# Weight loads three blocks ahead, a repeated tail in the routed rows and a later first split in a fused transformer layer

## What was changed

A routed row becomes 256 + 2 columns: its 192 values, columns 128 to 191 once more, then destination and weight. In the expert stage each half of a block's rows is then turned by two transposes of 128 columns; before it took one of 128, one of 64, and one ordinary matmul of 64 against the identity. GpSimd issues the up weights of block n+3 once the up products of block n+1 are done and before it scatters block n; one load fewer is issued in all. The first expert's split moves from step p = 0 of the first sequence to step p = 4 (NPAIR is 6).

```diff
-NBLK_LOADED = NBLK + 2
+NBLK_LOADED = NBLK + 1
-ROW = D + 2
+XW = 2 * P
+ROW = XW + 2
...
-            pool.wait_ge(b_h, 3)
-            load_weights(2, 0)
+            for u in range(2):
+                pool.wait_ge(b_h, 3 * u + 3)
+                load_weights(u + 2, u)
             pool.wait_ge(h_out, 16)
             scatter_results(0, 0)
-            with pool.Fori(0, NBLK // 2) as i:
+
+            def scatter_next(n, i, u):
+                pool.wait_ge(b_scat[1 - u], 32 * i + 32)
+                pool.sem_inc(y_free[1 - u], 1)
+                scatter_results(n, u)
+
+            with pool.Fori(0, NBLK // 2 - 1) as i:
                 for k in range(2):
                     n, u = 2 * i + 1 + k, 1 - k
-                    pool.wait_ge(b_h, 3 * n + 3)
+                    pool.wait_ge(b_h, 3 * n + 6)
                     pool.nop(nofuse=True)
-                    load_weights(n + 2, u)
-                    pool.wait_ge(b_scat[1 - u], 32 * i + 32)
-                    pool.sem_inc(y_free[1 - u], 1)
-                    scatter_results(n, u)
+                    load_weights(n + 3, 1 - u)
+                    scatter_next(n, i, u)
+            scatter_next(NBLK - 2, NBLK // 2 - 1, 1)
+            scatter_next(NBLK - 1, NBLK // 2 - 1, 0)
...
                 for j in range(2):
-                    pe.transpose(XB[:, j * P:(j + 1) * P], xr[u][:, j, 0:P], ident[:])
-                    pe.transpose(XB[0:64, BR + j * P:BR + (j + 1) * P], xr[u][:, j, P:D], ident[:])
-                    last = pe.matmul(XB[64:P, BR + j * P:BR + (j + 1) * P], xr[u][:, j, P:D], ident[:], start=True, stop=True)
+                    for kt in range(2):
+                        last = pe.transpose(XB[:, kt * BR + j * P:kt * BR + (j + 1) * P], xr[u][:, j, kt * P:(kt + 1) * P], ident[:])
...
-                act.activation(rows[1][:, :, 0:D], rows[0][:, :, 0:D], ACT.Copy).then_inc(r_copy, 1)
+                act.activation(rows[1][:, :, 0:XW], rows[0][:, :, 0:XW], ACT.Copy).then_inc(r_copy, 1)
...
+                    if first and p == NPAIR - 2:
+                        expert_high(b)
                     if p == 0:
-                        expert_high(b)
                         if not first:
+                            expert_high(b)
...
-                    last = dve.tensor_scalar(rows[0][:, m, 0:D], h_flat[:, bass.ds(t * D, D)], mv2[:, m, 0:1], rs[:, 1, m:m + 1],
-                                             ALU.subtract, ALU.mult)
+                    for to, first, width in ((0, 0, D), (D, P, XW - D)):
+                        last = dve.tensor_scalar(rows[0][:, m, to:to + width], h_flat[:, bass.ds(t * D + first, width)], mv2[:, m, 0:1],
+                                                 rs[:, 1, m:m + 1], ALU.subtract, ALU.mult)
...
+                    if first and p == NPAIR - 2:
+                        for part in range(3):
+                            expert_low(b, part)
...
-                        else:
-                            for part in range(3):
-                                expert_low(b, part)
```

More of the change, by code:

```diff
@@ L1221, in route_weights @@
                 step(dve.reciprocal(wts[:, 0, :], wts[:, 0, :]), r)
-                dve.tensor_copy(rows[0][:, :, D + 1], wts[:, 0, :])
-                dve.tensor_tensor(rows[1][:, :, D + 1], wts[:, 1, :], wts[:, 0, :], ALU.mult)
+                dve.tensor_copy(rows[0][:, :, XW + 1], wts[:, 0, :])
+                dve.tensor_tensor(rows[1][:, :, XW + 1], wts[:, 1, :], wts[:, 0, :], ALU.mult)
                 for c in range(2):
-                    dve.tensor_copy(rows[c][:, :, D].bitcast(I32), dest[:, c, bass.ds(r * MT, MT)])
+                    dve.tensor_copy(rows[c][:, :, XW].bitcast(I32), dest[:, c, bass.ds(r * MT, MT)])
             def row_max(b, p, m):
@@ L1426, in address_copy @@
                 dve.wait_ge(b_load[u], 16 * i + 16)
-                dve.tensor_copy(dst_next[u][:].bitcast(I32), xr[u][:, :, D:ROW].bitcast(I32)).then_inc(b_addr, 1)
+                dve.tensor_copy(dst_next[u][:].bitcast(I32), xr[u][:, :, XW:ROW].bitcast(I32)).then_inc(b_addr, 1)
             def hidden_low(n, u):
@@ L1483, in shape_constants @@
     pads = np.zeros((P, 2, ROW), np.float32)
-    pads[:, :, D] = (NTOK + P * np.arange(2)[None, :] + p[:, None]).astype(np.int32).view(np.float32)
+    pads[:, :, XW] = (NTOK + P * np.arange(2)[None, :] + p[:, None]).astype(np.int32).view(np.float32)
     return {
```

## The program it belongs to

```python
h = concatenate([tokenizer(x), txt], axis=1)               # 8 x 384 x 192
h = h + attention(layernorm(h))                            # 12 heads of 64
xf = layernorm(h).reshape(3072, 192)
topk_vals, topk_idx = top_k(xf @ Wr.T, 2)                  # 8 experts
routing_weights = softmax(topk_vals)
hid = gelu(einsum('th,efh->etf', xf, Wi) + bi)             # 768 hidden columns
expert_out = einsum('etf,ehf->eth', hid, Wo) + bo
h = h + sum over the two chosen experts of routing_weight * expert_out
```

## Where the time went without the edit

| | before |
|---|---|
| time, median of 3 runs | 996.67 us (995.75 to 1002.36) |
| profiled execution: its own time | 1005.71 us |
| profiled execution: span of the trace | 1003.8 us |
| TensorE (PE) busy | 848.6 us, 85% of the span |
| VectorE (DVE) busy | 608.5 us, 61% |
| ScalarE (ACT) busy | 510.0 us, 51% |
| GpSimd (POOL) busy | 357.0 us, 36% |
| mean granted TensorE clock | 0.94 of full speed |
| chain that ended last: share of waits for the up weights | 10% |

### Profiler output for the unedited kernel

The page is one execution under the profiler, slowest core; times in us unless marked ns, Lnnn a source line. Parts: engine busy times, 40 slices in busy tenths (PEclk is TensorE's granted clock), DMA queues, the critical chain, the costliest instruction groups (busy, mean ns, idle before and its releaser), DMA issues.

```text
span 1003.8 us, 19385 instructions
## 1 busy us (share of the span) xinstructions
PE 848.6 (85%) x5580; PEld 685.6 (68%) x5581; DVE 608.5 (61%) x1594; ACT 510.0 (51%) x1355; POOL 357.0 (36%) x400
## 2 busy tenths in 40 slices
PE   3648999999999999999999997258888789898894
PEld 1446668677686786677766775247887788887784
DVE  0367876877878878878788775314544434545353
ACT  1316765665657657657667563024344335353341
POOL 6721222243234242441432333303333333343434
PEclk9979999999999999999999999568989989999997
DMA  6422404004022040040040209545556665566655
GB/s 159 92 57 64 138 2 150 1 25 149 0 88 84 0 150 23 20 153 0 24 149 0 118 12 408 164 133 167 126 127 151 161 156 156 127 143 171 147 167 118
DMA packets 47133, 107.36 MB, mean 107 GB/s; under 512 B 6593, under 2 KB 36002, under 8 KB 39458
## 3 DMA queue, kind: packets, MB, share of 16 engines
q0 software_dynamic: 17392, 50.98, 19.9%
q1 hardware_dynamic: 29138, 55.24, 16.7%
q10 hardware_dynamic: 576, 0.79, 0.2%
HBM read 73.22 MB, written 33.88 MB: 107 GB/s over the span
## 4 chain that ended last, share of the span: by engine, by line
PE 43%; DVE 15%; issue 12%; DMA 12%; ACT 9%; POOL 5%; POOLq 2%; DVEq 1%; ACTq 0%; SPq 0%
DMA wu<-up_parts 10%; PE bank L803 8%; PE bank L652 7%; PE sbank L632 6%; PE bank L620 5%; PE bank L660 5%; ACT pr L904 4%; PE bank L611 4%; PE bank L643 4%; POOL g L421 3%; DVE pr L1244 3%; DVE nmax L1230 3%; ACT hg L1019 2%; DVE kT L1143 2%; ACT pT L890 1%
## 5 line engine op out<-in xcount | busy, mean ns | idle before, releaser
L471 POOL TENSOR_SCALAR pr<-pr,rinv 128x384 f32<-128x384 f32 x96 | 125.4, 1317 | 305.9 <-DVE rinv L1234 293.4
L904 ACT ACTIVATE pr<-sbank,nmax 128x384 f32<-128x384 f32 x288 | 165.1, 585 | 74.3 <-DVE nmax L1230 74.0
L503 POOL DMA_INDIRECT out<-yv,dst x62 | 97.9, 1580 | 204.8 <-DVE yv L1448 176.0
L803 PE MATMUL bank<-xT,wu 128*128 128x256 f32 x930 | 135.3, 312 | 37.1 <-DMA wu<-up_parts 37.1
L1019 ACT ACTIVATE hg<-bank,bi_t 128x256 f32<-128x256 f32 x186 | 77.8, 473 | 174.4 <-PE bank L803 174.4
L1432 DVE TENSOR_TENSOR hT<-hg,hT 128x512 fp32r<-128x512 f32 x93 | 61.6, 690 | 160.4 <-ACT hT L1024 160.4
L803 PEld LDWEIGHTS bank<-xT,wu 128*128 128x128 f32 x930 | 130.4, 222 | 41.1 <-issue 41.1
L1230 DVE TENSOR_REDUCE nmax<-sbank 128x2 f32<-128x768 f32 x144 | 133.3, 953 | 16.3 <-PE sbank L632 11.6
L643 PE MATMUL bank<-ident,pr 128*128 128x128 f32 x864 | 113.7, 278 | 18.3 <-DVE kT L1143 17.5
L643 PEld LDWEIGHTS bank<-ident,pr 128*128 128x128 f32 x864 | 97.5, 142 | 31.8 <-DVE kT L1143 28.3
L620 PE MATMUL bank<-xb,wq 128*128 128x384 f32 x480 | 110.5, 361 | 1.9 <-DVE xb L1127 1.7
(11 more groups left out here) (170 smaller groups left out, 1177.1 us busy)
## 6 DMA issues: line engine op xcount, KB each, us to landing
wu<-up_parts POOLq DMA_DIRECT2D x33, 1152.0 KB, 7.1
up_parts<-up SPq DMA_DIRECT2D x8, 1152.0 KB, 4.2
down_parts<-down SPq DMA_DIRECT2D x8, 1152.0 KB, 6.6
wd<-down_parts SPq DMA_DIRECT2D x1, 9216.0 KB, 27.1
xr<-routed_rows SPq DMA_DIRECT2D x32, 194.0 KB, 3.0
down<-in_WoT SPq DMA_DIRECT2D x8, 576.0 KB, 6.0
up<-in_WiT SPq DMA_DIRECT2D x8, 384.0 KB, 3.7
raw_last<-in_WiT SPq DMA_DIRECT2D x16, 192.0 KB, 4.3
```

What stands on the lines that cost most here:

```text
L471: pool.tensor_scalar(pr[p % 2][:, hd, 0, :], pr[p % 2][:, hd, 0, :], rinv[:, p % 2, 0, hd:hd + 1], None, ALU.mult).then_inc(p_norm, 1)
L803: last = pe.matmul(HB[q][:, c * BR:(c + 1) * BR], wu[u][:, w_, f * P:(f + 1) * P], xT[u][x_][:, kt, :], start=k == 0, stop=k == len(STACKE ...
L904: act.activation(pr[p % 2][:, hd, m, :], sbank[:, half + hd, 0:SEQ], ACT.Exp, bias=nmax[:, p % 2, m, hd:hd + 1], accum_out=rsum[:, p % 2, ...
```

## Forecast, written ahead of the run

The prediction took the expert stage's 31 blocks as bound by TensorE, which stalls in every second block. It summed 37 + 21 + 19 + 1 - 14 = 64 us, from 997 to 933 us, range 917 to 957 us.

## On the chip

Faster: a run takes 7.6% less time than it did.

The kernel took 924.01 us (median of 4 runs, 922.54 to 924.17) after the change and 999.51 us before (median of 4, 995.75 to 1002.89); the ratio is 0.9242, with a 95% interval of 0.9199 to 0.9286. The kernel before spread from 986.9 to 1005.0 us in the set of runs that goes with the experiments, and the ratios of that set are against its three lowest runs (986.9 to 996.5 us).

The account below looks back on a forecast made before the run.

Parts of the forecast that it names:

- the waits for the up weights would vanish: Expert stage, every second block: TensorE's 16 waits, 37.1 us in all, were expected to go once loads are issued earlier.
- the waits cost more than their idle time: Expert stage: 30 up products behind a wait took 4.95 us against about 3.6 us without; 21 us more gain.
- The even price of 1.3 us a wait: Up products of the expert stage: each of sixteen waits was taken to cost 1.3 us in slower products, 21 us together.
- The term of the transposes: Expert stage: transposes fall from 1.45 to about 0.85 us a block, 19 us over 31 blocks.
- The 14 us set against the gain: Loss for longer rows in scatters and loads, 64 more columns to normalise, and short waits for copies and the weights' queue.
- counted at zero: First expert's split: it only moves from one step to another, so no gain or loss was entered.
- The way to a slower kernel that the prediction named: Weights' queue: loads and scatters one behind the other, 10.7 us a block, about 1013 us; slower by over 1% 0.02.
- check of its terms by an ideal block: Expert stage: an ideal block of 8.0 us against 10.2 us before was taken as consistent with the larger terms.
- its three larger terms: Expert stage gains: 37 us of weight waits, 21 us of slow products behind them, 19 us of transposes.
- The one load fewer: End of the weight loads: one load less saves perhaps 1 us.

## Looking back

### Why the prediction was right in the total and wrong in its parts

The main cause: before, GpSimd issued the load of a block's up weights behind a scatter that had to wait for results, so that the load stood still for about 9 us after its buffer had come free, and TensorE stalled in every second block. Issuing the load ahead of that scatter, with one load fewer and nothing else changed, took the kernel to 943.9 us from 999.5 us. Of the 75.5 us between the medians that is 55.6 us; the new transposes brought 27.7 us once the loads were early, and the longer rows with the later split cost 7.8 us. (The runs of the kernel before spread over 18 us, so the first of these is the least sharp.) Put beside each other:

| | loads behind the scatter | loads ahead of the scatter |
|---|---|---|
| short rows, transposes as before | 999.5 us (1001.9 in a second set of runs) | 943.9 us |
| long rows, two transposes for each half of a block | 1017.4 us | 923.3 us |

In all four the first expert's split stands at its old place; the whole change, with the later split, took 924.0 us.

- That the waits for the up weights would vanish held: 37.1 us became none. The prediction had the load go out as soon as the products that free its buffer end. It goes a little later: at one such place they end at 766.3 us, GpSimd is still busy with two scatters that it began at 764.59 and 766.47 us, and the load follows at 767.75 us. The products that read it began at 777.60 us, 9.9 us later, and a load landed in 6.9 us (median).
- That the waits cost more than their idle time held: 21 us were forecast for products behind a wait at a lower granted clock, and the up products' busy time fell by 19.6 us (135.3 to 115.7); the stage's mean granted clock rose from 0.92 to 0.99, with a block of the new kernel (800.1 to 807.5 us) wholly on the upper of the two levels (2.4 GHz, granted clock 1.00). The even price of 1.3 us a wait did not hold: behind 11 of the 16 waits the 30 products took 5.1 to 6.6 us, behind the other five 3.7 to 3.8 us, hardly more than the 3.6 us without a wait. That one block's price times 16 came out close was luck. The Trainium skill, "TensorE: Matmul & The Clock Gate", section "What's actually happening", says that the lower clock is the default and that activity lifts it; the trace agrees in part, with 0.68 in a stretch behind a stall and 1.00 in blocks without one, but also 1.00 behind a stall of 2.96 us.
- The term of the transposes was mis-sized, and its place in the sum was wrong. The prediction took the stage as bound by TensorE and expected 0.6 us a block, 19 us in all, as one summand among others; the 0.85 us that it left for the new transposes came from no row, and they took 0.45 us. With the loads early, putting the old transposes back cost 27.7 us, 0.90 us a block. With the loads late, the new transposes and the longer rows brought no gain at all: that kernel took 1017.4 us, and TensorE's waits for the weights grew from 37.1 to 66.5 us. The path of two blocks ran from a load's landing over up products, gelu, results and scatters to the next landing, and none of TensorE's transposes lay on it. No run had the longer rows without the new transposes while the loads were late, so their shares in that slowing are not known. The Trainium skill, "Perfetto Trace Analysis", section "Transposes", advises a real transpose over an ordinary matmul; 1.45 us of TensorE against 0.45 us a block agrees, but in time it paid here only once TensorE was what set the pace.
- The 14 us set against the gain were too much. The copies of the transposed rows made TensorE wait 0.4 us in the whole stage, although in four blocks read they were done only 0.15 to 0.25 us before it needed them, and the queue of the weights, 71.6% busy, caused no wait for the weights. With the loads early and the old transposes kept, the longer rows and the later split cost 7.8 us, 7.0 of them ahead of the expert stage; with the whole change the stage began 5.7 us later than before.
- The later split of the first expert's weights was counted at zero. With it put back at its old step the expert stage began 2.6 us earlier (672.0 against 674.6 us), but the medians differ by only 0.7 us with runs that overlap.
- The way to a slower kernel that the prediction named, load and scatter one behind the other at 10.7 us a block, did not come: a block takes 7.43 us.
- The prediction's check of its terms by an ideal block did not bear them out: 10.2 less 8.0 us over 31 blocks is 68 us, and its three larger terms add up to 77 us. The one load fewer was put at 1 us; the stretch behind the last up product got 0.4 us shorter.

The account of the traces: the stage is 86.8 us shorter, of which 37.1 us are waits, 19.6 us up products, now at a higher clock, and 27.9 us transposes (0.90 us a block, from the pair of kernels with early loads), with 2.2 us left over; less 5.7 us ahead of it, and with 0.4 us at the end, this gives the 81.5 us. The forecast's 64 us lack 9 us of transposes, and deduct 8 us too much; with both it would have been 81 us. It was taken from 997 us, below the 1003.8 us of the trace, so the measured 924.0 us is only 9 us under the forecast of 933 us. That the total came so near was in part luck: the gain was forecast 17 us smaller than the traces have it, and about half of that was made up by the lower start.

### What to carry to other kernels

An engine that issues DMAs in program order delays a load by whatever it waits for ahead of it, here by about 9 us; put the issue whose buffer is free ahead of the issue that waits for results. A saving on an engine that is stalled by a loop elsewhere can turn into a longer stall (here 37.1 us of waits became 66.5 us), so list what lies on the loop from one landing to the next before adding up savings, and take the loop away first.

### What was not expected of the hardware

Taking work from TensorE did not make the kernel faster while the loads were late. With the longer rows and the shorter transposes, and nothing else changed, it became slower: the mean granted clock of the stage fell from 0.92 to 0.88, and the same 930 up products took 143.7 us in place of 135.3; that the longer waits alone did this was not shown. The price of a stall also varies much: in the kernel before, 30 products took 3.70 us behind a wait of 2.96 us (granted clock 1.00) and 6.56 us behind one of 2.92 us (0.52), against about 3.6 us without a wait. The same load of 1152 KB landed in 5.6 us (median) in the kernel with the early loads alone and in 6.9 us after the whole change, where GpSimd issues it right behind a scatter; with the longer rows, the later split and the old transposes it was 5.5 us, so the longer rows alone do not explain it, and the cause was not tried.
